# Memory retrieval by halves, and attention probabilities spread by TensorE, in a convolution, memory, attention and scan kernel

**Profile.** How to read it: one execution, slowest core, us unless ns; L and a number is a source line. 1 busy time by engine, 2 the same in 40 slices (tenths; PEclk the granted TensorE clock), 3 DMA queues, 4 the chain that set the end, 5 groups by cost and what they waited for, 6 DMA issues and landing times.

```text
span 322.0 us, 7857 instructions
## 1 busy us (share of the span) xinstructions
PE 276.3 (86%) x3219; PEld 182.6 (57%) x3219; DVE 230.5 (72%) x434; ACT 147.6 (46%) x337; POOL 166.9 (52%) x235
## 2 busy tenths in 40 slices
PE   8699799999999999999999998898767788594562
PEld 3243356777887777777777777433335635133132
DVE  0824736477787777778777786646968996799954
ACT  2002475555665555566555555340237504983002
POOL 9810003876876777788788877000002850596401
PEclk9999999999999999999999999999999879869569
DMA  7100000000000000000000000000000000000001
GB/s 298 83 0 0 2 1 0 5 2 3 2 2 3 2 4 0 4 3 3 3 2 2 2 2 4 1 0 0 2 2 0 0 2 1 0 0 1 0 0 67
DMA packets 900, 4.10 MB, mean 13 GB/s; under 512 B 96, under 2 KB 96, under 8 KB 864
## 3 DMA queue, kind: packets, MB, share of 16 engines
q1 hardware_dynamic: 864, 3.59, 2.8%
HBM read 3.06 MB, written 0.52 MB: 11 GB/s over the span
## 4 chain that ended last, share of the span: by engine, by line
PE 61%; DVE 31%; issue 4%; ACT 3%; POOL 0%; DVEq 0%; POOLq 0%; ACTq 0%
PE ps L1130 14%; PE ps L1125 9%; PE ps L1140 6%; PE ps L1116 6%; PE ps L1017 3%; DVE arena_mem L750 3%; PE ps L1101 3%; DVE rb L963 3%; PE ps L1052 2%; PE ps L992 2%; DVE arena_att L878 2%; DVE arena_att L949 2%; PE ps L1225 2%; PE ps L1275 2%; DVE arena_conv L962 2%
## 5 line engine op out<-in xcount | busy, mean ns | idle before, releaser
L992 PE MATMUL ps<-zero 128*128 128x512 bf16 x139 | 37.4, 421 | 3.8 <-DVE uf L898 2.5
L347 POOL TENSOR_SCALAR z_e<-z_sq 128x128 f32<-128x128 f32 x32 | 9.6, 301 | 54.8 <-ACT z_sq L479 53.6
L750 DVE TENSOR_TENSOR arena_mem<-ps,arena_mem 128x512 f32<-128x512 f32 x48 | 31.5, 685 | 7.3 <-PE ps L1140 7.3
L488 ACT ACTIVATE arena_mem<-ps 128x512 f32<-128x512 f32 x45 | 26.9, 598 | 15.0 <-PE ps L1130 13.1
L333 POOL TENSOR_TENSOR arena_mem<-arena_mem,keep_e 128x512 f32<-128x512 f32 x32 | 33.5, 1046 | 0.0
L341 POOL TENSOR_TENSOR arena_mem<-arena_mem,keep_d 128x512 f32<-128x512 f32 x32 | 33.4, 1043 | 0.0
L1130 PE MATMUL ps<-const_sb,arena_mem 128*128 128x128 f32 x180 | 29.5, 287 | 0.0
L992 PEld LDWEIGHTS ps<-zero 128*128 128x128 bf16 x139 | 13.9, 107 | 25.8 <-issue 10.7
L1125 PE MATMUL ps<-act_u,arena_mem 128*64 128x16 f32 x512 | 20.6, 211 | 3.8 <-DVE arena_mem L750 3.8
L1140 PE MATMUL ps<-arena_mem 32*128 32x128 f32 x512 | 23.0, 295 | 0.0
L1125 PEld LDWEIGHTS ps<-act_u,arena_mem 128*64 128x64 f32 x512 | 17.9, 137 | 8.5 <-issue 8.4
(11 more groups left out here) (270 smaller groups left out, 670.4 us busy)
## 6 DMA issues: line engine op xcount, KB each, us to landing
param_sb<-param SPq DMA_DIRECT2D x1, 1001.5 KB, 8.3
arena_conv<-band SPq DMA_DIRECT2D x1, 768.0 KB, 6.3
const_sb<-const SPq DMA_DIRECT2D x1, 711.0 KB, 4.9
xs_sb<-xs SPq DMA_DIRECT2D x1, 512.0 KB, 3.6
out<-xh SPq DMA_DIRECT2D x2, 256.0 KB, 2.0
```

The costliest lines, as they stand in the source:

```text
L488: act.activation(we[:, 1, :] if m == 1 else wd[:, m, :], ps[:, bank, :], ACT.Copy, scale=scale).then_inc(sem(cp), 1)
L750: dve.tensor_tensor(by_pair(w11 if m == 1 else we[:, m, :]), momentum(m), by_pair(qe[:, m, :]), ALU.add)\
L992: pe.matmul(ps[:, bank, :], zero_bf[:, 0:P], zero_bf[:, :], start=True, stop=True)
```

**Starting point.**

| | us |
|---|---|
| median of 3 runs (324.37 to 325.2) | 324.79 |
| the profiled execution | 323.77 |
| its span | 322.0 |
| PE busy | 276.3 (86%) |
| DVE busy | 230.5 (72%) |
| POOL busy | 166.9 (52%) |
| ACT busy | 147.6 (46%) |

**Task.**

```python
# second block: after 16 update steps of a two-layer residual MLP memory per image
final = jax.tree.map(lambda p: jnp.mean(p, axis=0), paramsT)   # mean over the 8 images
q = _l2norm(jnp.einsum('btcd,de->btce', x, Wq))
for w1, w2 in final:
    q = q + jax.nn.gelu(q @ w1) @ w2
x = x + q
...
# third block: 8 heads of 8 channels, 3x3 neighbours at dilation 3
k = _unfold(k, KERNEL, DILATION).reshape(b, NUM_HEADS, dph, k2, h * w)
v = _unfold(v, KERNEL, DILATION).reshape(b, NUM_HEADS, dph, k2, h * w)
attn = jnp.einsum('bndm,bndkm->bnmk', q, k) * scale
attn = jax.nn.softmax(attn, axis=-1)
out = jnp.einsum('bnmk,bndkm->bnmd', attn, v)
```

**Modification.** In the last memory step the mean of w10 is formed in PSUM: first of the sum that doesn't hold the last gradient (br10), then the gradient itself is added by one product with keys copied to both halves (dup64). The inverse norms of the queries are turned inside that step. Queries, up products, GELUs, down products and sums of the retrieval go by halves of 512 columns. Keys are copied by ACT in halves, and the first three products with them are taken by halves. The maximum is taken over eight scores and then with the ninth. The probabilities go straight from their 128x128 tile to 1024 columns by eight products with 64 rows each of a 0/1 matrix (head_spread, 512 new columns of constants). The sum of the exponentials is formed by four additions on POOL; of the nine products with v, POOL adds four, PE adds three tiles (two, and POOL's sum) in PSUM, and DVE the rest. The diff, cut to its core:

```diff
-UP_BANKS = ((0, 1, 3, 7), (0, 1, 2, 3))
+UP_BANKS = ((4, 7, 6, 5), (1, 2, 3, 0))
+DOWN_BANKS = ((4, 6), (7, 5))
...
+            def exp_sum(out, a, b, n):
+                if n:
+                    pool.wait_ge(sem("exp_sum"), n)
+                pool.tensor_tensor(out, a, b, ALU.add).then_inc(sem("exp_sum"), 1)
+
+            pool.wait_ge(sem("exp_done"), 2)
+            exp_sum(zs, ex[:, 0:4 * P], ex[:, 4 * P:8 * P], 0)
+            exp_sum(zs[:, 0:2 * P], zs[:, 0:2 * P], zs[:, 2 * P:4 * P], 1)
+            exp_sum(zs[:, 0:P], zs[:, 0:P], zs[:, P:2 * P], 2)
+            exp_sum(rs[:, :], zs[:, 0:P], ex[:, 8 * P:9 * P], 3)
+
+            for n in range(1, 4):
                 pool.wait_ge(sem("pv_ready"), n + 1)
                 if n > 1:
-                    pool.wait_ge(sem("odd_sum"), n // 2)
-                pool.tensor_tensor(prod[0], prod[0], prod[1 + n // 2 % 2], ALU.add).then_inc(sem("odd_sum"), 1)
-
-            pool.wait_ge(sem("pv_ready"), NK + 1)
-            pool.tensor_tensor(xc[:, acc_half(0)], acc[:, acc_half(0)], xc[:, acc_half(0)], ALU.add).then_inc(sem("x3_ready"), 1)
-
-            pool.wait_ge(sem("pv_ready"), NK + 2)
+                    pool.wait_ge(sem("pool_pv"), n - 1)
+                pool.tensor_tensor(pv[0], pv[0], pv[n], ALU.add).then_inc(sem("pool_pv"), 1)
+
+            pool.wait_ge(sem("attended"), 1)
+            pool.tensor_tensor(xc[:, acc_half(0)], pv[8][:, acc_half(0)], xc[:, acc_half(0)], ALU.add).then_inc(sem("x3_ready"), 1)
...
+                    cols = slice((n % 2 * 2 + n // 2) * BANK, (n % 2 * 2 + n // 2 + 1) * BANK)
                     act.wait_ge(sem("zf_done"), 4 * i + n + 1)
-                    act.activation(uf[:, n * BANK:(n + 1) * BANK], ps[:, UP_BANKS[i][n], :], ACT.Gelu_apprx_tanh).then_inc(sem("uf_ready"), 1)
+                    act.activation(uf[:, cols], ps[:, UP_BANKS[i][n], :], ACT.Gelu_apprx_tanh).then_inc(sem("uf_ready"), 1)
                 if i == 0:
...
-            act.wait_ge(sem("aqkv_done"), 3)
+            for half in range(2):
+                act.wait_ge(sem("ak_done"), half + 1)
+                act.activation(kpad[:, 2 * half:2 * half + 2, 3:3 + H, 3:3 + W], bhw(ps[:, 2 + half, :], 2), ACT.Copy).then_inc(sem("ak_ready"), 1)
+            act.wait_ge(sem("av_done"), 1)
...
-            def spread_heads(n, slot):
-                if n >= 2:
-                    act.wait_ge(sem("att_tp"), n - 1)
-                act.activation(attx[n % 2][:, :].rearrange("p (h d) -> p h d", d=C // NHD),
-                               psf[:, 6 * BANK + slot * P:6 * BANK + (slot + 1) * P].unsqueeze(2).broadcast_to([P, P, C // NHD]),
-                               ACT.Copy).then_inc(sem("attx_ready"), 1)
-
-            for n in range(NK + 1):
-                if n in (0, 4, 8):
-                    act.wait_ge(sem("p_tp"), n // 4 + 1)
-                spread_heads(n, n % 8)
-
 
...
+                    if n == 1 and j % 2 == 0:
+                        cols = slice(j // 2 * BANK, (j // 2 + 1) * BANK)
+                        dve.wait_ge(sem("hf_done"), 3 + j // 2)
+                        link(dve.tensor_tensor(xc[:, cols], ps[:, DOWN_BANKS[1][j // 2], :], xh[:, cols], ALU.add))
...
-            updated_w10(NS)
+            dve.wait_ge(sem("qraw"), 2)
+            for half in range(2):
+                dve.wait_ge(sem("inv_tp"), half + 2)
+                dve.tensor_tensor(qt[:, half * BANK:(half + 1) * BANK], qraw[:, half * BANK:(half + 1) * BANK], ps[:, 6 - half, :], ALU.mult)\
+                   .then_inc(sem("qt_ready"), 1)
+
+            def mean_columns(m, new):
+                dve.wait_ge(sem(new), NS + 1)
+                link(dve.tensor_reduce(wms[:, m, :], we[:, m, :].rearrange("p (b d) -> p d b", b=8), AX_X, ALU.add))
+                dve.tensor_scalar(wme[:, m, :], wms[:, m, :], 1.0 / B, None, ALU.mult).then_inc(sem("wm_sum"), 1)
+
             updated(0, "w20_new", "g20", NS)
             updated(1, "w11_new", "g11", NS)
+            mean_columns(0, "w20_new")
             updated(2, "w21_new", "g21", NS)
-
-            dve.wait_ge(sem("qraw"), 2)
-            dve.wait_ge(sem("inv_tp"), 2)
-            dve.tensor_tensor(qt[:, :], qraw[:, :], psf[:, 4 * BANK:6 * BANK], ALU.mult).then_inc(sem("qt_ready"), 1)
-
-            dve.wait_ge(sem("w20_new"), NS + 1)
-            link(dve.tensor_reduce(wms[:, 0, :], we[:, 0, :].rearrange("p (b d) -> p d b", b=8), AX_X, ALU.add))
-            dve.tensor_scalar(wme[:, 0, :], wms[:, 0, :], 1.0 / B, None, ALU.mult).then_inc(sem("wm_sum"), 1)
-
-            dve.wait_ge(sem("w21_new"), NS + 1)
-            link(dve.tensor_reduce(wms[:, 2, :], we[:, 2, :].rearrange("p (b d) -> p d b", b=8), AX_X, ALU.add))
-            dve.tensor_scalar(wme[:, 2, :], wms[:, 2, :], 1.0 / B, None, ALU.mult).then_inc(sem("wm_sum"), 1)
-            dve.wait_ge(sem("hf_done"), 1)
-            dve.tensor_tensor(hf[:, :], psf[:, 4 * BANK:6 * BANK], qt[:, :], ALU.add).then_inc(sem("hf_ready"), 1)
-            dve.wait_ge(sem("hf_ready"), 1)
-            link(dve.tensor_tensor(xh[:, :], xc[:, :], hf[:, :], ALU.add))
-            dve.wait_ge(sem("hf_done"), 2)
-            link(dve.tensor_tensor(xc[:, :], psf[:, 6 * BANK:8 * BANK], xh[:, :], ALU.add))
+            mean_columns(2, "w21_new")
+            dve.wait_ge(sem("qt_ready"), 2)
+            for half in range(2):
+                cols = slice(half * BANK, (half + 1) * BANK)
+                dve.wait_ge(sem("hf_done"), half + 1)
+                dve.tensor_tensor(hf[:, cols], ps[:, DOWN_BANKS[0][half], :], qt[:, cols], ALU.add).then_inc(sem("hf_ready"), 1)
+                dve.wait_ge(sem("hf_ready"), half + 1)
+                link(dve.tensor_tensor(xh[:, cols], xc[:, cols], hf[:, cols], ALU.add))
             group_norm(1)
...
-            for n in range(NK):
+            def times_k(n, first, end):
+                for half in range(first, end):
+                    dve.wait_ge(sem("aq_done"), half + 1)
+                    dve.wait_ge(sem("ak_ready"), half + 1)
+                images = slice(2 * first, 2 * end)
+                dve.tensor_tensor(bhw(prod[n % 4], J)[:, images], bhw(psf[:, 0:2 * BANK], J)[:, images], shifted(kpad, n)[:, images],
+                                  ALU.mult).then_inc(sem("qk_dve"), end - first)
+
+            for n in range(3):
+                times_k(n, 0, 1)
+            for n in range(3):
+                times_k(n, 1, 2)
+            for n in range(3, NK):
                 if n >= 4:
                     dve.wait_ge(sem("qk_sum"), n - 3)
-                dve.tensor_tensor(bhw(prod[n % 4], J), bhw(psf[:, 0:2 * BANK], J), shifted(kpad, n), ALU.mult).then_inc(sem("qk_dve"), 1)
-
-            scores = psf[:, 2 * BANK:2 * BANK + NK * P].rearrange("p (k n) -> p k n", k=NK)
+                times_k(n, 0, 2)
+
+            dve.wait_ge(sem("qk_sum"), NK - 1)
+            link(dve.tensor_reduce(mx[:, :], scores[:, 0:NK - 1, :].rearrange("p k n -> p n k"), AX_X, ALU.max))
             dve.wait_ge(sem("qk_sum"), NK)
-            link(dve.tensor_reduce(mx[:, :], scores.rearrange("p k n -> p n k"), AX_X, ALU.max))
+            link(dve.tensor_tensor(mx[:, :], mx[:, :], scores[:, NK - 1, :], ALU.max))
             for first, end in EXP_PARTS:
                 dve.tensor_tensor(att[:, first:end, :], scores[:, first:end, :],
                                   mx[:, :].unsqueeze(1).broadcast_to([P, end - first, P]), ALU.subtract).then_inc(sem("sub_ready"), 1)
             dve.wait_ge(sem("av_ready"), 1)
 
-            def att_cols_of(n):
-                return psf[:, n % 3 * 2 * BANK:(n % 3 + 1) * 2 * BANK]
-
-            def times_v(n):
-                dve.wait_ge(sem("att_tp"), n + 1)
-                if n >= 5 and n % 2:
-                    dve.wait_ge(sem("odd_sum"), n // 2 - 1)
-                if n >= 6 and n % 2 == 0:
-                    dve.wait_ge(sem("even_sum"), n // 2 - 2)
-                out = prod[1 + n // 2 % 2] if n % 2 else acc if n == 2 else prod[3] if n else prod[0]
-                dve.tensor_tensor(bhw(out, J), bhw(att_cols_of(n), J), shifted(vpad, n), ALU.mult).then_inc(sem("pv_ready"), 1)
-
-            def add_even(n):
-                dve.wait_ge(sem("pv_ready"), n + 1)
-                if n > 4:
-                    dve.wait_ge(sem("even_sum"), n // 2 - 2)
-                dve.tensor_tensor(acc[:, :], acc[:, :], prod[3], ALU.add).then_inc(sem("even_sum"), 1)
-
             for n in range(NK):
-                times_v(n)
-                if n == 1:
-
-                    dve.wait_ge(sem("exp_done"), 2)
-                    link(dve.tensor_reduce(rs[:, :], ex.rearrange("p (k n) -> p n k", k=NK), AX_X, ALU.add))
+                dve.wait_ge(sem("spread"), n + 1)
+                dve.tensor_tensor(bhw(pv[n], J), bhw(att_cols_of(n), J), shifted(vpad, n), ALU.mult).then_inc(sem("pv_ready"), 1)
+                if n == 4:
+                    dve.wait_ge(sem("exp_sum"), 4)
```

(224 more changed lines are left out.)

4 lines of the change are left out of this document (2 added, 2 removed).

**Effect.** New time over old: 0.9702, so faster.

The changed kernel took 315.43 us (median of 4 runs, 313.03 to 317.2), the kernel before 325.0 us (4 runs, 324.37 to 325.39). The ratio is 0.9702, with a 95% interval of 0.9636 to 0.9769: about 3% faster. The execution that was profiled is the slowest of the four, 317.2 us with a span of 315.4 us; the fastest had a span of 311.2 us and a mean granted clock of 0.965 instead of 0.950.

A forecast was written before the change was run, and what follows sets the result against it. No engine is full; a chain of dependent steps alternating between TensorE, ScalarE and VectorE sets the time. Gains 5 - 0.6 + 1.5 + 0.7 + 2.2 + 4.3 = 13.1 us, less 0.9 us held back, gave 312.6 us, between 308.8 and 316.8.

The forecast's parts named there:

- reserve for waits between the engines: Whole kernel: 0.9 us held back from the summed gain of 13.1 us for engines waiting on each other.
- Retrieval: Last memory step through second norm's statistics: first up product 2.3 us earlier, statistics about 5 us earlier, 0.6 us taken back.
- fillers in front of the norm: Ahead of the second norm's group sum: fourteen filler products would take back 0.6 us of the gain.
- Scores: Attention's products with keys: copies by halves start them about 1.5 us earlier; the maximum over eight of nine saves 0.7 us.
- The way of the probabilities: From exponential to first product with v: eight 64-row products near 0.68 us bring it to 240.3 from 242.56, 2.2 us.
- Values: First product with v to third norm's statistics: sums leave VectorE, 22.0 us becomes 17.7 us, 4.3 us less.
- the other side that I had named: Attention and scan: lower TensorE clock and GpSimd slowing VectorE's additions cost over 13 us, ending at 326; slower 0.02.

**Why the prediction was right, and where its terms were off.**

The forecast was 312.6 us, faster, in a range of 308.8 to 316.8 us. The measured 315.43 us lies in it: a gain of 9.6 us where 12.2 us were forecast, from 324.8 us. The direction and the mechanism, shorter links in a chain of dependent steps, were right. The size was not: the terms summed to 13.1 us and measured 10.15 us, too much by 1.48 us for the values, 1.12 us for the retrieval and 0.51 us for the way of the probabilities, and too little by 0.16 us for the scores. Of this, 0.9 us were covered by a reserve for waits between the engines that named none of them, and the rest by a range 8 us wide; that is luck as much as pricing. The slowest of the four executions, 317.2 us, lies above the range.

Stages are counted here between events on VectorE: the retrieval from a copy in step 15 of the memory loop to the end of the second norm's statistics, the scores and the way of the probabilities from there to the first product with v, the values from there to the start of the third norm's statistics.

The main cause of the gain is that three stages on the chain of dependent steps became shorter by 10.15 us together, of which the retrieval gave 3.28 us, the scores and the way to the first product with v 4.05 us, and the values 2.82 us. With only the retrieval changed, the 3.28 us stood in the same stage and the kernel took 320.88 us; with only attention changed, the other 6.87 us stood in theirs and it took 316.89 us (325.27 us before in that comparison). The two gains in whole time, 4.4 and 8.4 us, don't add up to the 9.6 us of both; the stages do. The whole times hold the scatter outside them too: over eight profiles 2.1 us in the start of the convolution, 1.7 us in its length and 1.5 us in the last products. With the sums put back on VectorE, and the probabilities still spread by TensorE, the values took 22.39 us instead of 19.18 us, so moving the sums is worth 3.2 us.

Retrieval: 4.4 us forecast, 3.28 us measured. I had put its first up product 2.3 us earlier and the statistics 5 us earlier, less 0.6 us for fillers in front of the norm. Counted from the same copy in step 15, the first up product came only 1.19 us earlier (12.52 us after the copy, 13.71 us before). Two things were missing: TensorE waits 0.67 us for ScalarE's copy before it may turn the inverse norms, and the four products of the mean take 1.09 us in the last step too, on the way to the first up product. Behind it the halves gave what was forecast: the statistics started 4.01 us earlier, 2.82 us of it behind the first up product (2.7 forecast). But the later half's sum stands between the two pairs of statistics, so that their end, which the norm needs, came only 3.28 us earlier. The fillers took back nothing: from the last statistics to the copy of the group sums it was 1.36 us in both kernels.

Scores: the nine products with keys end 1.61 us earlier, counted from the second norm's statistics (1.5 forecast), and the maximum over eight scores saves 0.75 us (0.7 forecast). Both right.

The way of the probabilities: 2.2 us forecast, 1.69 us measured. The step that failed is the price of a spread, the eight 64-row products that bring one tile of probabilities to 1024 columns. I took the 0.68 us of eight head sums; the first spread took 1.16 us and the later ones 1.09 us. The two have other shapes: the head sums 128 rows, 32 outputs and four places in the array's columns, the spreads 64 rows, 128 outputs and two places in its rows.

Values: 4.3 us forecast, 2.82 us measured. The step that failed is TensorE's pace at the first products with v. In the change the first spreads followed each other every 1.63 us, 1.09 us of spread and 0.54 us of two products of zeros, while VectorE needs 1.13 us for a product. That paced the first four products, and I hadn't counted those fillers at all. With them taken out, and nothing else, the stage took 17.76 us, where I had expected 17.7 us for the change itself; the 1.42 us between the two are the fillers. The dearer spread alone does not hold VectorE up, and at the price I had taken, spread and fillers would have come to 1.22 us, just above a product. The idea behind the term held: the sums leave VectorE, and GpSimd ended its three additions at 247.51, ahead of TensorE's use of them at 251.80.

The clock: the other side that I had named, a lower clock through attention and the scan and VectorE's additions slowed by GpSimd's, didn't come. The clock was 1.00 over 237 to 260 us, the additions took 1.22 us, and from the third norm's statistics to the last products it was 47.84 us after and 47.82 us before. But I had priced no loss outside the three stages. The profiled execution lost 1.69 us in the convolution and 1.53 us in the last products, ahead of the change and behind it. In both TensorE's clock was at 1.2 GHz for a part of the time: over 16 to 20 us it was granted 0.67 of full speed, and in the kernel before 1.00; over the last products 0.65 (304 to 309 us), and before 1.00 (312 to 316 us). The slow convolution needs no part of the change: the kernel before with nothing but unused constants added had it too (12.23 us) at 323.8 us, and attention alone, with as many constants, had the fast one. The slow last products showed in two of the four profiles that have both parts of the change, and in none of the other four; with the new constants sent last the whole change ran them in 2.93 us. Nor does the idle time of TensorE ahead of the convolution decide it: after 2.65 us of it one kernel ran the products in 10.54 us and two others in 12.24 us. What does decide it is open. The Trainium skill says, in "TensorE: Matmul & The Clock Gate", section "What's actually happening", that the hardware's activity window runs freely and isn't reset by the kernel's start. The same convolution at either level in different profiles (10.54 and 12.23 us) fits that, but no trace here shows the window.

**What to carry to other kernels.**

Price a small product by a row of the same shape, outputs and row groups included: four 128-row products with 128 outputs took 1.09 us in the kernel before and after, and the eight of 64 rows took the same 1.09 us, while the eight head sums with 32 outputs took 0.68 us. When work moves from the engine on the chain to a neighbour, run through the neighbour's own order, fillers included; there, 1.4 us of the gain hid behind six products of zeros. And cut the traces into stages before a result is read: here the stages repeat to 0.1 us, while two runs of one kernel differ by 4 us.

**What the runs showed of the hardware.**

Products on different halves of the rows follow each other at half the distance: the instructions of the spreads took 68 ns each (16 in 1.09 us), those of the 128-row products with 128 outputs and 128 columns 136 ns (8 in 1.09 us), though a single one is recorded at 272 and 275 ns. The Trainium skill states it in "TensorE: Matmul & The Clock Gate", section "The mechanism": tiles at different row positions overlap. The trace agrees with its 68 beside 136 ns.

With the sums put back, a VectorE addition with both inputs in SBUF that started at 253.58 took 1.92 us beside a GpSimd addition that ran from 251.16 to 254.41. One that started at 251.00, just ahead of GpSimd's, took 1.22 us, and it was GpSimd's that took 3.25 us instead of 2.37 us. In the change VectorE's additions took 1.22 us; GpSimd had ended its third at 247.51. "SBUF — State Buffer" of the Trainium skill, section "Who interferes with whom", says that a VectorE instruction with two SBUF inputs contends with a GpSimd instruction that reads SBUF. The trace agrees with its 1.92 beside 1.22 us.

The same 12 products of the convolution took 10.54 us in three of the eight profiles and 12.23 or 12.24 us in five, and the last products 2.93 us in six and 4.45 or 4.46 us in two.
